# A comparison against each partition's own number, written with a repeated row in place of a scalar operand

## The chip, the cores and the metric

One Trainium2 chip, one core of it. The metric is the device time of one execution in microseconds (us); lower is better. The core has five engines that matter here: TensorE (PE, with its weight loads shown as PEld), VectorE (DVE), ScalarE (ACT), GpSimd (POOL) and SyncE (SP), and 16 DMA engines that move data between HBM and the on-chip memory SBUF. TensorE writes its results to a second on-chip memory, PSUM. Each engine runs its own instruction stream in order; they meet at semaphores.

## The reference, cut to what matters

The program is one block of a graph network over 6250 nodes of 256 features and 200000 edges, sorted by target node. It computes a layer norm, a two-layer graph attention network (layer 1: 4 heads of 128 channels; layer 2: 1 head of 256 channels), adds a linear-attention mix of the same normed input, and then a mixture of eight experts with the two best chosen for each node.

The change sits in the graph attention. For each layer and each head:

```python
h = (x @ W).reshape(n, heads, out_ch)
al_s = jnp.einsum('nhc,hc->nh', h, a_src)
al_d = jnp.einsum('nhc,hc->nh', h, a_dst)
logits = jax.nn.leaky_relu(al_s[src] + al_d[dst], NEG_SLOPE)
m = jax.lax.stop_gradient(jax.ops.segment_max(logits, dst, num_segments=n))
e = jnp.exp(logits - m[dst])
denom = jax.ops.segment_sum(e, dst, num_segments=n)
msg = h[src] * (e / denom[dst])[:, :, None]
out = jax.ops.segment_sum(msg, dst, num_segments=n)
```

So each edge needs the row `h[src]` of its source node, the term `al_d[dst]` of its target node, a running maximum over the edges of one target, and a sum over them.

## The kernel before, in words

The program runs in stages: a first stage (norm, projections, tables of the edges), walk 1 (attention layer 1), a stage that finishes layer 1, walk 2 (attention layer 2, with the work of the mix placed between its steps), a stage that finishes layer 2 and sorts nodes to experts, and the experts. Both walks are one function, `walk_pass`, called with `H=4, A=2` heads and parts in walk 1 and `H=1, A=1` in walk 2.

A walk goes over the sorted edges in 83 chunks. A chunk is `CS=10` steps of `TPS=2` tiles of 128 edges, `CT=20` tiles in all. The edges of one step belong to one window of 128 nodes. Per chunk:

- POOL (`gather`, L871) issues 20 indirect DMAs, one per tile, that fetch 128 rows of the table `h` from HBM into `ring`. The ring holds 2 chunks in walk 1 and 3 in walk 2; a gather waits until TensorE has multiplied the tiles that lay in its place before (`multiplied`). The list of row numbers, `index`, is in SBUF.
- SP loads `index`, `meta`, `win`, the resets of the scans, and `hitT` (L777): a row of 2560 place numbers (each edge's place 0 to 127 in its window), written to all 128 partitions as bf16.
- DVE turns `hitT` into one-hots (L1185, `hits_turned`): on partition w each place is compared with w, so that an element is 1 where the edge's target is node w of the window. This is the line that the change touches. It is done in place, once per chunk, one chunk ahead of its use.
- TensorE multiplies these one-hots with the target terms of the window (L944, `spread_targets`), which gives every edge its `al_d[dst]`. DVE reduces them to `dt` (L1189), and in `terms` (L1195, L1199) joins them with the source terms out of the gathered rows; this is where DVE waits for the rows of the next chunk (`rows_in`).
- Scans over the edges follow on DVE with small TensorE transposes between (L1204 to L1225), then `gaps` (L1230 to L1239), ACT's exponentials (L886), and `ratios` (L1249).
- For the sums, DVE makes the other one-hots, `hit` (L1244, `hits`), ACT and DVE scale the rows (L906, L1260), TensorE multiplies (L1047) into three PSUM buffers, and DVE adds each step into `acc` (L1277).

The operands `count` and `weight_k` of L1244 and L1260 lie in PSUM; so does `pM`, the input of L1277. L1225 (`full_max`, a scan with two inputs in SBUF) and L1155 (`bias_input`, `xb + rbias`, walk 2 only) read two operands from SBUF.

The order in one chunk's DVE stream is written by hand. Its part around the change:

```python
                    add(c, i, r, 6, at[6])
                    if n:
                        gaps(*n)
                    if later:
                        hits_turned(*later)
                    add(c, i, r, 7, at[7])
```

Here `n` is the next chunk and `later` the one after that.

Of the kernel before, what the change touches and what calls it, by code (L numbers as in the profile page):

```python
# [10 lines left out]
ALU = mybir.AluOpType  # L11
# [3 lines left out]
BF16 = mybir.dt.bfloat16  # L15
AX_X = mybir.AxisListType.X

P = 128
# [23 lines left out]
W = P  # L42
# [5 lines left out]
CT = CS * TPS  # L48
# [71 lines left out]
def spread(ap, axis, n):  # L120

    shape = list(ap.shape)
    return ap.unsqueeze(axis).to_broadcast(shape[:axis] + [n] + shape[axis:])
# [438 lines left out]
def walk_pass(nc, k, d, layer, H, A, F, attn, acc, table):  # L562
# [15 lines left out]
    AHEAD = RS * CS  # L578
    PBUF = 3
    HBUF = 3  # L580
    assert CHUNKS * CS >= STEPS and CHUNKS * CS <= SP
    assert TURN % RS == 0 and TURN % TS == 0 and TURN % IS == 0 and TURN * CS % PBUF == 0 and TURN * CGROUPS % HBUF == 0
    with ExitStack() as ctx:
        m = Memory(nc, ctx, f"walk{layer}")
# [4 lines left out]
        hitT = m.sb("hitT", [W, CT * P], BF16)  # L589
# [1 line left out]
        goal = m.sb("goal", [P, CS, 3, 2 * H], BF16)  # L591
        resets = m.sb("resets", [RK, 2, 2, P])
        through = m.sb("through", [1, 2, 2, H, CT + 1])
        reset0 = m.sb("reset0", [1, 2])
        dt = m.sb("dt", [P, CT, 2 * H])
        best = m.sb("best", [P, H, CT + 1])
        ahead_max = m.sb("ahead_max", [RK, P])
# [3 lines left out]
        carry = m.sb("carry", [RK, 2])  # L601
        pair = m.sb("pair", [P, 2, H, CT + 1])
        gap = m.sb("gap", [P, H, CT + 1])
        ratio = m.sb("ratio", [1, H])
        rescale = m.sb("rescale", [P, H])
        hit = m.sb("hit", [P, HBUF, GROUP, W])
        pM = m.ps("pM", [P, PBUF, A, 512])
        pC = m.ps("pC", [P, 512])
        pK = m.ps("pK", [P, 512])
# [69 lines left out]
        hitT_ready = m.sem("hitT_ready")  # L679
# [62 lines left out]
        def tables_ready(r):  # L742

            return tables_in[r % IS // PAIR]

        def tables_of(i, r):

            return (i * (TURN // IS) + r // IS + 1) * 32
# [10 lines left out]
        with nc.Block() as block:  # L759
# [175 lines left out]
            def _(pe):  # L935
# [98 lines left out]
                def multiply(c, i, r, s):  # L1034
# [9 lines left out]
                    for u in range(TPS):  # L1044
                        t = s * TPS + u
                        for a in range(A):
                            last = nc.tensor.matmul(pM[:, b, a, 0:WIDE], hit[:, (r * CGROUPS + g) % HBUF, t % GROUP, :],  # L1047
                                                    ring[:, r % RS, t, a * HALF_ROW:a * HALF_ROW + WIDE], start=(u == 0), stop=(u == TPS - 1))
# [29 lines left out]
            def _(dve):  # L1078
                nc.vector.tensor_copy(left[:, :, :], attn[:, :, :])
                nc.vector.tensor_copy(count, k["count"][:, 0:W])  # L1080
                nc.vector.memset(best[:, :, :], -BIG)
                nc.vector.memset(pair[:, :, :, :], 0.0)
                nc.vector.memset(row_ahead[:, :], -BIG)
# [98 lines left out]

                def hits_turned(n, i, r):
                    dve.wait_ge(place_in, (n + 1) * 16)
                    nc.vector.tensor_scalar(hitT[:, :], hitT[:, :], k["node"][0:W, 0:1], None, ALU.is_equal).then_inc(hitT_ready, 1)  # L1185

                def terms(n, i, r):
                    dve.wait_ge(spread_out, n + 1)
# [52 lines left out]
                def hits(c, i, r, g):  # L1241
                    dve.wait_ge(tables_ready(r), tables_of(i, r))
                    dve.wait_ge(multiplied, c * CS + (g + 1 - HBUF) * (GROUP // TPS) + AHEAD)
                    nc.vector.tensor_tensor(hit[:, (r * CGROUPS + g) % HBUF, :, :], spread(count, 1, GROUP), spread(meta[:, 0, r % IS, g * GROUP:(g + 1) * GROUP], 2, W),  # L1244
                                            ALU.is_equal).then_inc(hits_ready, 1)
# [33 lines left out]
                def chunk(c, i, r):  # L1279
# [34 lines left out]
                    if later:  # L1314
                        hits_turned(*later)
# [9 lines left out]
                    if mixing:  # L1325
                        mix_step(c, 9)

                hits_turned(0, 0, 0)
                terms(0, 0, 0)
                scan_tiles(0, 0, 0)  # L1330
                scan_ends(0, 0, 0)
                scan_through(0, 0, 0)
                hits_turned(1, 0, 1)
                gaps(0, 0, 0)
                hits(0, 0, 0, 0)
# [816 lines left out]
def build_program(nc, d, until=99):  # L2152
    with ExitStack() as ctx:
# [23 lines left out]
        with nc.sbuf_tensor("acc1", [P, NT, 2, 2 * P + 4], F32) as acc:  # L2177
            walk_pass(nc, k, d, 1, HEADS1, 2, F1, k["attn1"], acc, d["h1"])
            with nc.sbuf_tensor("self_share1", [P, NT, HEADS1], F32) as share, nc.sbuf_tensor("rdenom1", [P, NT, HEADS1], F32) as rdenom:
                k.update(self_share=share, rdenom=rdenom)  # L2180
                finish_layer1(nc, k, d, acc)
# [3 lines left out]
        with nc.sbuf_tensor("acc2", [P, NT, 1, D + 2], F32) as acc:  # L2185
            walk_pass(nc, k, d, 2, 1, 1, D, k["attn2"], acc, d["h2"])
            with nc.sbuf_tensor("down", [P, NEXP, HID // P, D], F32) as down:
                finish_layer2(nc, k, d, acc, down)
                expert_pass(nc, k, d, down)
# [45 lines left out]
```

## Time and profile before

| | |
|---|---|
| median of 3 runs | 5659.02 us (5653.44 to 5663.86) |
| profiled execution, its own time | 5653.59 us |
| its span, first to last instruction | 5651.8 us |
| walk 1, first to last gather | 180.31 to 2311.12 us |
| walk 2, first to last gather | 2528.79 to 4633.09 us |
| busy share of the span: PE, DVE, ACT, POOL | 77%, 54%, 53%, 65% |

The durations below come from the one profiled execution, so a sum is made against its 5653.59 us. The two walks take 4235.11 us of the span. Times of instructions are in us from the start of the span; a mean is in ns. A line "A <- B: t, n" says that the engine of A sat idle for t us in n places until B released it; "issue" stands for idle time that nothing in the profile explains.

### The profile page before, as it was taken

How to read it: one execution, taken by the hardware profiler on the slowest of the kernel's cores; microseconds unless marked ns; L12 is line 12 of the kernel's file. 1: busy time of each engine (PE TensorE's matmuls, PEld its weight loads, DVE VectorE, ACT ScalarE, POOL GpSimd, SP SyncE). 2: the span in 40 equal slices, each digit the busy share in tenths (PEclk: the TensorE clock that was granted, in tenths of full speed). 3: DMA queues.
4: the chain of work that ended last, by engine and by line, in shares of the span. 5: the costliest groups of instructions: out<-in, count | busy, mean ns of one | idle time of the engine just before them, and what ended most of it. 6: DMA issues, size and time to landing. Idle time of an engine off the chain costs nothing. (4 is left out here: it accounts for less than half of the span.)

```text
span 5651.8 us, 82730 instructions
## 1 busy us (share of the span) xinstructions
PE 4335.7 (77%) x21069; PEld 3336.5 (59%) x21069; DVE 3078.8 (54%) x8587; ACT 3010.0 (53%) x10079; POOL 3660.6 (65%) x3778
## 2 busy tenths in 40 slices
PE   7588888888888888775766667666565656899998
PEld 4466666666666666553444444444444435788887
DVE  5477777777777777654545545454454548211111
ACT  2677777777777777674545455453333334122221
POOL 0577777777777777457777777777777762344443
PEclk9789899999999998897778777787777775999999
DMA  5788878888888888435455444444556547443332
GB/s 188 236 242 242 243 234 244 241 243 241 243 243 244 240 243 238 144 119 145 138 143 143 138 144 138 143 140 140 170 159 171 159 119 238 143 129 129 127 127 74
DMA packets 427478, 1021.41 MB, mean 181 GB/s; under 512 B 115224, under 2 KB 207632, under 8 KB 426758
## 3 DMA queue, kind: packets, MB, share of 16 engines
q0 software_dynamic: 229312, 718.64, 44.4%
q1 hardware_dynamic: 197142, 296.44, 15.7%
q8 instruction: 181, 2.97, 0.2%
q14 instruction: 283, 2.32, 0.1%
q10 hardware_dynamic: 560, 1.05, 0.1%
HBM read 952.23 MB, written 65.48 MB: 180 GB/s over the span
## 5 line engine op out<-in xcount | busy, mean ns | idle before, releaser
L871 POOL DMA_INDIRECT walk_ring<-s_h,walk_index x3320 | 3200.0, 964 | 1169.5 <-issue 936.7
L1047 PE MATMUL walk_pM<-walk_ring,walk_hit 128*128 128x262 f32 (+1 forms) x9960 | 2776.8, 431 | 29.6 <-DVE acc L1275 18.0
L1047 PEld LDWEIGHTS walk_pM<-walk_ring,walk_hit 128*128 128x128 f32 x9960 | 2024.2, 211 | 449.9 <-issue 73.5
L906 ACT ACTIVATE walk_ring<-walk_ring 128x128 f32<-128x128 f32 (+1 forms) x6640 | 2134.3, 414 | 5.4
L1277 DVE TENSOR_TENSOR acc<-walk_pM,acc 128x520 f32 (+1 forms) x1494 | 834.3, 558 | 584.9 <-PE walk_pM L1047 564.4
L886 ACT ACTIVATE walk_ring<-walk_gap 128x40 f32<-128x40 f32 (+1 forms) x249 | 54.1, 259 | 1664.9 <-DVE walk_gap L1239 1664.9
L951 PE MATMUL walk_pC<-all_ident,walk_best 128*84 128x128 f32 (+1 forms) x166 | 61.7, 372 | 1032.2 <-DVE walk_best L1195 1032.2
L951 PEld LDWEIGHTS walk_pC<-all_ident,walk_best 128*84 128x84 f32 (+1 forms) x166 | 20.5, 124 | 1094.6 <-issue 1094.6
L1244 DVE TENSOR_TENSOR walk_hit<-walk_pK,walk_meta 128x512 f32<-128x512 f32 x830 | 561.1, 676 | 11.8
L2075 ACT ACTIVATE expert_hT<-expert_pH,expert_b 128x256 f32<-128x256 f32 x448 | 188.1, 471 | 594.7 <-PE expert_pH L2126 594.7
L1195 DVE TENSOR_TENSOR walk_best<-walk_ring,walk_dt 128x40 f32<-128x40 f32 (+1 forms) x249 | 47.1, 217 | 735.3 <-DMA walk_ring<-s_h,walk_index 735.2
L2126 PE MATMUL expert_pH<-expert_xT,expert_w 128*128 128x256 f32 x1792 | 397.5, 380 | 1.7 <-issue 1.7
L2138 PE MATMUL expert_pO<-down,expert_hT 128*128 x1792 | 395.9, 379 | 0.0
L2126 PEld LDWEIGHTS expert_pH<-expert_xT,expert_w 128*128 128x128 f32 x1792 | 341.4, 191 | 48.9 <-issue 2.3
L2138 PEld LDWEIGHTS expert_pO<-down,expert_hT 128*128 128x128 f32 x1792 | 336.3, 190 | 43.5
L2050 POOL DMA_INDIRECT out_dram<-expert_total,all_token_out x112 | 113.8, 1016 | 313.1 <-DVE expert_total L2092 306.8
L1260 DVE TENSOR_TENSOR walk_ring<-walk_ring,walk_pK 128x512 f32<-128x512 f32 x415 | 279.8, 674 | 0.1
L2083 DVE COPY expert_xT<-expert_pX 128x512 f32<-128x512 f32 x56 | 38.7, 692 | 361.9 <-PE expert_pX L2115 361.9
L897 ACT COPY walk_goal<-walk_target 128x24 bf16 (+1 forms) x1660 | 190.3, 199 | 39.3 <-issue 39.2
L2087 DVE TENSOR_TENSOR expert_out<-expert_pO,expert_b 128x256 f32<-128x256 f32 x112 | 47.6, 425 | 293.0 <-PE expert_pO L2138 293.0
L2045 POOL DMA_INDIRECT expert_total<-out_dram,all_token_in x112 | 107.6, 961 | 139.0 <-DMA out_dram<-expert_total,all_token_out 117.9
L2037 POOL DMA_INDIRECT expert_xin<-s_y,all_token_in x112 | 107.5, 959 | 126.4 <-POOLq L99 91.9
(320 smaller groups left out, 4030.1 us busy)
## 6 DMA issues: line engine op xcount, KB each, us to landing
walk_hitT<-s_places SPq DMA_DIRECT2D x166, 640.0 KB, 5.5
expert_w<-in_fw_dram SPq DMA_DIRECT2D x56, 1024.0 KB, 5.4
walk_ring<-s_h,walk_index POOLq DMA_INDIRECT x3320
walk_xk<-s_xT SPq DMA_DIRECT2D x98, 128.0 KB, 4.3
down<-in_fw_dram SPq DMA_DIRECT2D x8, 1024.0 KB, 11.8
s_h<-first_h_out SPq DMA_DIRECT2D x7, 1056.0 KB, 4.3
finish_rows<-s_h SPq DMA_DIRECT2D x7, 1056.0 KB, 6.2
walk_resets<-s_resets SPq DMA_DIRECT2D x82, 84.0 KB
```

What stands on the lines that cost most here:

```text
L871: pool.indirect_dma_start(ring[:, r % RS, t, :], None, table, bass.IndirectOffsetOnAxis(ap=index[:, r % TS, t:t + 1], axis=0)).then_inc(ro ...
L897: last = nc.scalar.copy(goal[:, s, :, :], target[:, at[s], :, :])
L906: last = nc.scalar.activation(row, row, ACT.Copy, scale=ring[:, r % RS, t, at + FH:at + FH + 1])
L1047: last = nc.tensor.matmul(pM[:, b, a, 0:WIDE], hit[:, (r * CGROUPS + g) % HBUF, t % GROUP, :], ring[:, r % RS, t, a * HALF_ROW:a * HALF_RO ...
L1244: nc.vector.tensor_tensor(hit[:, (r * CGROUPS + g) % HBUF, :, :], spread(count, 1, GROUP), spread(meta[:, 0, r % IS, g * GROUP:(g + 1) * G ...
L1260: nc.vector.tensor_tensor(rows, rows, spread(weight_k[:, g * GROUP:(g + 1) * GROUP], 2, FH), ALU.mult).then_inc(dve_scaled, 1)
L1277: nc.vector.tensor_tensor(to, pM[:, b, :, 0:OUT], to, ALU.add).then_inc(added, 1)
L2045: pool.indirect_dma_start(total[:, h % 4, :], None, d["out"], bass.IndirectOffsetOnAxis(ap=k["token_in"][:, h:h + 1], axis=0)).then_inc(to ...
L2050: pool.indirect_dma_start(d["out"], bass.IndirectOffsetOnAxis(ap=k["token_out"][:, h:h + 1], axis=0), total[:, h % 4, :], None, bounds_che ...
L2075: nc.scalar.activation(hT[:, t % 2, c, :], pH[:, j, c % HB, :], ACT.Gelu, bias=b1[:, e, c:c + 1]).then_inc(h_ready, 1)
L2126: last = nc.tensor.matmul(pH[:, j, c % HB, :], w1[:, t % WS, kk, c * P:(c + 1) * P], xT[:, t % 2, kk, :], start=(kk == 0), stop=(kk == DK ...
L2138: last = nc.tensor.matmul(pO[:, q, 0:D], hT[:, t % 2, c, q * P:(q + 1) * P], w2[:, e, c, :], start=(c == 0), stop=(c == HC - 1))
```

## The change

The comparison at L1185 is written with another instruction. Before, a `tensor_scalar` compares the 2560 places of a partition with one scalar per partition, taken from the column `k["node"][0:W, 0:1]` (float32, partition w holds w). After, a `tensor_tensor` compares them with a second tensor: a row of 8 bf16 elements, all equal to w, which is read again and again (320 times) by a step of 0. The row, `own_place`, is a new tile in SBUF, filled once per walk by a `tensor_copy` ahead of the walk. To make room, the tiles `reset0` and `ratio` become two parts of one tile; the instructions that use them stay the same.

```diff
     AHEAD = RS * CS
     PBUF = 3
     HBUF = 3
+    OWN = 8
...
-        reset0 = m.sb("reset0", [1, 2])
+        reset0_ratio = m.sb("reset0_ratio", [1, 2 + H])
+        reset0, ratio = reset0_ratio[:, 0:2], reset0_ratio[:, 2:2 + H]
...
-        ratio = m.sb("ratio", [1, H])
         rescale = m.sb("rescale", [P, H])
         hit = m.sb("hit", [P, HBUF, GROUP, W])
+        own_place = m.sb("own_place", [W, OWN], BF16)
...
                 nc.vector.tensor_copy(count, k["count"][:, 0:W])
+                nc.vector.tensor_copy(own_place[:, :], k["node"][0:W, 0:1].to_broadcast([W, OWN]))
...
                 def hits_turned(n, i, r):
                     dve.wait_ge(place_in, (n + 1) * 16)
-                    nc.vector.tensor_scalar(hitT[:, :], hitT[:, :], k["node"][0:W, 0:1], None, ALU.is_equal).then_inc(hitT_ready, 1)
+                    of = hitT[:, :].rearrange("w (t e) -> w t e", e=OWN)
+                    nc.vector.tensor_tensor(of, of, spread(own_place[:, :], 1, CT * P // OWN), ALU.is_equal).then_inc(hitT_ready, 1)
```

`spread(ap, axis, n)` inserts an axis of n elements with a step of 0.

## Rows read from the trace of the kernel before

**Rows 1.** The page, part 1: busy time and share of the span of each engine.
```profile
PE 4335.7 (77%) x21069; PEld 3336.5 (59%) x21069; DVE 3078.8 (54%) x8587; ACT 3010.0 (53%) x10079; POOL 3660.6 (65%) x3778
```

**Rows 2.** Windows over the two walks: span, busy us by engine, clock, DMA share.
```profile
180.31:2311.12 2130.81, 1788.51 (x8984) 1406.85 (x8985) 1545.08 (x3930) 1588.79 (x5974) 1601.09 (x1660) 0.90 0.81 242
2528.79:4633.09 2104.30, 1328.48 (x6438) 927.39 (x6438) 1030.25 (x3221) 948.72 (x2836) 1598.89 (x1660) 0.77 0.52 148
```

**Rows 3.** Timeline of a quiet stretch in walk 2, POOL and DVE: start, length.
```profile
3402.99 0.94 POOL L871 DMA_INDIRECT walk_ring<-s_h,walk_index  x1 [0.30 <-issue]
...
3403.88 0.68 DVE L1244 TENSOR_TENSOR walk_hit<-walk_pK,walk_meta 128x512 f32<-128x512 f32 x1
...
3404.24 0.95 POOL L871 DMA_INDIRECT walk_ring<-s_h,walk_index  x1 [0.31 <-issue]
```

**Rows 4.** Timeline of POOL: first and last gather of each walk (1660 each).
```profile
180.31 0.94 POOL L871 DMA_INDIRECT walk_ring<-s_h,walk_index  x1 [117.73 <-DMA walk_index<-s_index]
...
2310.17 0.94 POOL L871 DMA_INDIRECT walk_ring<-s_h,walk_index  x1 [0.30 <-issue]
...
2528.79 0.96 POOL L871 DMA_INDIRECT walk_ring<-s_h,walk_index  x1 [16.64 <-DMA walk_index<-s_index]
...
4632.14 0.95 POOL L871 DMA_INDIRECT walk_ring<-s_h,walk_index  x1 [0.30 <-issue]
```

**Rows 5.** Waits of POOL: total us, times, longest.
```profile
POOL walk_ring L871 <- issue: 936.7, 3026, 1.8
...
POOL walk_ring L871 <- PE walk_pM L1047: 98.5, 292, 2.0
```

**Rows 6.** Groups by form on DVE: busy us, mean ns, idle before.
```profile
L1277 DVE TENSOR_TENSOR acc<-walk_pM,acc 128x520 f32 x747 | 520.0, 696 | 258.4 <-PE walk_pM L1047 241.0 <-DVE acc L1277 17.4
L1277 DVE TENSOR_TENSOR acc<-walk_pM,acc 128x258 f32 x747 | 314.3, 421 | 326.5 <-PE walk_pM L1047 323.4 <-DVE acc L1277 1.7 <-issue 0.7
...
L1185 DVE TENSOR_SCALAR walk_hitT<-walk_hitT,all_node 128x2560 bf16<-128x2560 bf16 x166 | 146.9, 885 | 3.6 <-DMA walk_hitT<-s_places 3.3 <-issue 0.3
...
L1195 DVE TENSOR_TENSOR walk_best<-walk_ring,walk_dt 128x40 f32<-128x40 f32 x166 | 31.3, 230 | 223.7 <-DMA walk_ring<-s_h,walk_index 223.6
...
L1155 DVE TENSOR_TENSOR walk_xb<-walk_xb,walk_rbias 128x256 f32<-128x256 f32 x49 | 17.7, 397 | 0.0
...
L1195 DVE TENSOR_TENSOR walk_best<-walk_ring,walk_dt 128x20 f32<-128x20 f32 x83 | 15.8, 190 | 511.6 <-DMA walk_ring<-s_h,walk_index 511.6
...
L457 DVE CAST first_place_b<-first_place 128x1792 bf16<-128x1792 f32 x1 | 1.1, 1075 | 0.0
```

**Rows 7.** Timeline around L1185, once in walk 1, once in walk 2.
```profile
1249.47 0.95 POOL L871 DMA_INDIRECT walk_ring<-s_h,walk_index  x1 [0.30 <-issue]
1250.50 0.88 DVE L1185 TENSOR_SCALAR walk_hitT<-walk_hitT,all_node 128x2560 bf16<-128x2560 bf16 x1
1250.72 1.48 POOL L871 DMA_INDIRECT walk_ring<-s_h,walk_index  x1 [0.30 <-PE walk_pM L1047]
...
2741.40 1.15 POOL L871 DMA_INDIRECT walk_ring<-s_h,walk_index  x1 [0.30 <-PE walk_pM L1047]
2741.55 0.88 DVE L1185 TENSOR_SCALAR walk_hitT<-walk_hitT,all_node 128x2560 bf16<-128x2560 bf16 x1
```

**Rows 8.** All uses of hitT: ns least/median/most, first and last start us.
```profile
L1185 DVE TENSOR_SCALAR walk_hitT<-walk_hitT,all_node x166: 851/881/993, 184.2 to 4617.1; 128x2560 bf16<-128x2560 bf16 x166
```

**Rows 9.** Timeline around L1225 (walk 1) and L1155 (walk 2).
```profile
1886.38 0.95 POOL L871 DMA_INDIRECT walk_ring<-s_h,walk_index  x1 [0.30 <-issue]
...
1887.57 0.52 DVE L1225 TENSOR_TENSOR_SCAN walk_back_max<-walk_resets,walk_carry,walk_ahead_max 84x128 f32<-84x128 f32 x1
1887.63 0.95 POOL L871 DMA_INDIRECT walk_ring<-s_h,walk_index  x1 [0.30 <-issue]
...
4436.55 0.95 POOL L871 DMA_INDIRECT walk_ring<-s_h,walk_index  x1 [0.30 <-issue]
4437.37 0.72 DVE L1155 TENSOR_TENSOR walk_xb<-walk_xb,walk_rbias 128x256 f32<-128x256 f32 x2
4437.80 1.11 POOL L871 DMA_INDIRECT walk_ring<-s_h,walk_index  x1 [0.30 <-issue]
```

## The prediction

> **What bounds the kernel now.** I read the shares of the page first. TensorE looks like the bound with 77%, POOL second with 65% [rows 1]. These are means over stages, so the windows come next. The two walks hold 4235.11 us of the span, and in both POOL does exactly 1660 gathers [rows 2]. The timeline of POOL then tells what a gather costs beyond its own 0.95 us: in a quiet stretch one starts at 3402.99 and the next at 3404.24, so they follow each other every 1.25 us, whatever DVE does meanwhile [rows 3]. The floor of a walk is its count times this period: 1659 x 1.25 = 2073.75 us. From first to last gather walk 1 takes 2310.17 - 180.31 = 2129.86 us and walk 2 takes 4632.14 - 2528.79 = 2103.35 us [rows 4]. So POOL's string of gathers sets the length of both walks to within 56.1 + 29.6 = 85.7 us. The waits agree: nearly all idle time of POOL in the walks is the 0.30 us that belongs to each gather, and where TensorE is named it is 98.5 us over 292 times, 0.34 us each, hardly more than these 0.30 [rows 5]. TensorE, DVE and ACT have room. DVE itself waits for gathered rows once per chunk, 223.6 us in walk 1 and 511.6 us in walk 2 [rows 6], that is 2.7 and 6.2 us per chunk of 83.
>
> So one question decides: does the new instruction stop the gathers for longer or shorter than the old one?
>
> **What the old instruction costs the gathers.** L1185 takes 0.885 us on average [rows 6]. Around it the string breaks [rows 7]. At 1250.50 it starts 1.03 us after a gather's start; the next gather, at 1250.72, takes 1.48 in place of 0.95 us and ends 0.82 us after L1185 does. At 2741.55 it starts 0.15 us after a gather's start, and it is that gather that is stretched, to 1.15 us; it ends 0.12 us after L1185. I went through all 166 of these instructions (from 184.2 to 4617.1 us [rows 8]), each against the gather under way when it starts, and took as lost what the time from gather to gather exceeds 1.25 us by:
>
> - 62 start within the first 0.57 us of a gather's period (mean 0.193): 15.2 us lost;
> - 12 start between 0.57 and 0.72 (mean 0.665): 3.3 us;
> - 81 start between 0.72 and 1.16 (mean 0.998): 48.8 us;
> - 11 start later (mean 1.223): 3.5 us.
>
> Together 70.8 us of the 85.7. Ten of the 93 in the middle two groups lost 0.8 to 1 us more than the others. All of the 70.8 us goes away with the old instruction.
>
> **What the new instruction costs them.** It reads two operands from SBUF. The trace has instructions that do so while gathers run, and others that don't. L1244 has one of its inputs in PSUM; it runs from 3403.88 to 3404.56, over the start of a gather, which takes 0.95 us as always [rows 3]. L1155 has both inputs in SBUF; its pair ends at 4437.37 + 0.72 = 4438.09, over the start of the gather of 4437.80, and that one takes 1.11 us: it ends at 4438.91, 0.82 us after L1155, the same distance as behind the old instruction [rows 7, 9]. Where such an instruction starts less than some 0.07 us ahead of a gather, it is the one that gives way: L1225 at 1887.57 takes 0.52 us, and the gather of 1887.63 its usual 0.95 [rows 9]. L1155 and L1225 leave a gather alone that started well before them; the old instruction does not (2741.55).
>
> The Trainium skill, page "SBUF — State Buffer", section "Who interferes with whom", says the same of the first point: a DVE instruction with two SBUF inputs contends with a GpSimd instruction that reads SBUF, because its second input comes through the read interface that both share. By that rule the gather's reading of its index is what waits; the trace agrees with the stop, in the 1.11 us above, and tells nothing of the interface.
>
> This gives the sum. A free gather that starts 1.25 us after the one under way ends 1.25 + 0.946 = 2.196 us after that one's start. If the new instruction starts at s in the period and takes D, the next gather ends at s + D + 0.825. It loses s + D - 1.371 us, if s is under 1.16 or so; for a later start the second next gather is met, at s + D - 2.621.
>
> D is not in the trace: no two-input instruction with only 2-byte operands is in it. The bounds: not under the old 0.885 us, and not over what a float32 `tensor_tensor` would take for 2560 elements. L1277 takes 696 ns for 520 elements and 421 ns for 258 [rows 6], so 1.05 ns per element and 0.15 us fixed: 2.84 us. Between them: the CAST of L457 reads 1792 float32 elements in 1075 ns, L1185 2560 bf16 elements in 885 ns [rows 6]; less 0.15 us fixed that is 0.52 and 0.29 ns per element, so halving the width of the source nearly halves the time. I take half of 1.05 ns for the new instruction: 2560 x 0.525 = 1.34 us, and 0.13 us fixed, as in L1155 (397 ns for 256 elements [rows 6]). D = 1.47 us.
>
> The Trainium skill, page "VectorE: DVE Perf Modes", section "The perf-mode tier table", gives `tensor_tensor` on bf16 in SBUF two elements per cycle, 1224 ns for 2048; by it D would be an estimated 1.49 us and the sum 3 us higher. No run shown here has such a row.
>
> With the starts as they are (they follow from the landing of rows and the scans, both ahead of this instruction, so I leave them):
>
> - 62 x (0.193 + 0.099) = 18.1 us;
> - 12 x (0.665 + 0.099) = 9.2 us;
> - 81 x (0.998 + 0.099) = 88.9 us;
> - 11 x (1.223 + 1.47 - 2.621) = 0.8 us.
>
> That is 117.0 us, 46.2 more than the 70.8 that go. The early starts cost as before, the late ones 0.6 us more each, which is just the longer D.
>
> With D = 0.885 us the same sum gives 43.6 us (27 us gained, 5626); with D = 2.84 us 344 us (273 lost, 5927).
>
> **The other edits.** DVE's own queue grows by 0.585 us per chunk. Behind L1185 wait the additions of steps 7 to 9, `ratios`, and the first one-hots and scaling of the next chunk, and for these TensorE's first product of it. All that is hidden by DVE's later wait for gathered rows at L1195, 2.7 us per chunk in walk 1 and 6.2 in walk 2: I take nothing. Were that cover gone in walk 1, it would cost 83 x 0.585 = 48.6 us. The filling of `own_place` is two small instructions in the program, ahead of a walk's first rows; the merged tile changes no instruction. Nothing for both.
>
> The forecast is 5653.6 + 46.2 = 5700 us. The profiled execution lies 5.4 us under the median of the runs, inside their spread of 10 us, so I don't correct for it. Its own range: D from 1.40 to 1.55 us gives 35 to 59 us more; starts spread evenly over the period would give some 34; the ten long losses, if they stay, 10. So 5685 to 5725.
>
> **The rivals.**
>
> *The gathers run through (faster).* If the new instruction doesn't stop a gather at all, the 70.8 us are gained: 5583 us. For it: the gather under way is left alone by L1155 and L1225, and only the part at a gather's start is at stake. Against it: the stretched gather of 4437.80, and the second operand is read for the whole of the instruction. The Trainium skill, in the same section of "SBUF — State Buffer", says that a `tensor_tensor` was seen not to stall DMAs, since making descriptors needs the write interface (which it calls inferred); by that rule this rival would be right, and the 1.11 us speaks against it. Chance 0.13. The point from which the sign turns is D = 1.17 us: each 0.1 us of D is worth 15.5 us, from 155 starts.
>
> *One element at a time (much slower).* If the repeated row of 8 keeps the instruction at the rate of float32, D is 2.84 us and the time 5927 us. For it: no 2-byte row with two inputs in the trace, and rows of only 8 elements; against it: the halving seen in one-input instructions. Chance 0.07.
>
> *No difference.* The stop is the same in kind, but shorter than I reckon (D near 1.17 us, or a second operand that is read only part of the time, or starts that move early in the period): 5654 us. Chance 0.06.
>
> **How the numbers follow.** A measurement of this kernel can tell about 0.2%, 11 us, from no change. Forecast 0.74 (5685 to 5725), gathers run through 0.13, one element at a time 0.07, no difference 0.06. Slower is 0.74 + 0.07 = 0.81, same 0.06, faster 0.13. The range leaves out the first and second rivals, 0.20 together, and takes in the case of no difference and an error of 20 us above the forecast's range: 5645 to 5745.
>
> **What would show it.** L1185's successor takes 1.47 us in its row (bounds 0.885 and 2.84). Gathers that begin under it end 0.82 us after it, and none is stretched by an instruction that begins early within it. First to last gather grows by about 29 us in walk 1 and 17 us in walk 2 (the same sum over the starts of each walk), while DVE's wait at L1195 stays above zero. The forecast is wrong if gathers that begin under the new instruction take 0.95 us, if the starts within the period move, or if POOL begins to wait for TensorE for more than 0.34 us a time.

## The result, and the profile after

The changed kernel takes 5731.45 us (median of 4 runs, 5728.76 to 5737.93), the kernel before 5657.66 us (4 runs). The ratio is 1.0131, 95% interval 1.0116 to 1.0147: 73.8 us slower, where 46 us were forecast. That is 31 us over the 5700 of the forecast and 6 us over its own range (5685 to 5725), inside the wider 5645 to 5745. The profiled execution is the slowest of the four, 5737.93 us.

The windows over the two walks of the changed kernel, us of span, then busy us of PE, PEld, DVE, ACT and POOL, answer to [rows 2]:

```profile
179.70:2355.20 2175.50, 1808.29 (x8983) 1400.18 (x8984) 1597.27 (x3930) 1589.35 (x5975) 1636.77 (x1660) 0.91 0.80 237
2573.50:4716.30 2142.80, 1302.49 (x6438) 911.13 (x6438) 1076.77 (x3223) 950.04 (x2836) 1636.68 (x1660) 0.77 0.51 146
```

The walks grew by some 45 and 38 us (these windows are cut within 0.5 us of the first and the last gather), the rest of the span by next to nothing. DVE is busy 52 us more in walk 1 and 47 us more in walk 2, and POOL 36 and 38 us more, with as many gathers. First and last gather of each walk give the lengths that answer to [rows 4]:

```profile
180.13 0.95 POOL L873 DMA_INDIRECT walk_ring<-s_h,walk_index  x1 [117.80 <-DMA walk_index<-s_index]
...
2354.56 0.95 POOL L873 DMA_INDIRECT walk_ring<-s_h,walk_index  x1 [0.30 <-issue]
...
2573.85 1.02 POOL L873 DMA_INDIRECT walk_ring<-s_h,walk_index  x1 [16.35 <-DMA walk_index<-s_index]
...
4715.43 0.95 POOL L873 DMA_INDIRECT walk_ring<-s_h,walk_index  x1 [0.30 <-issue]
```

That is 2174.43 us for walk 1 (44.6 more, where some 29 were forecast) and 2141.58 us for walk 2 (38.2 more, where 17 were), 82.8 us together. The groups by line on POOL say in which form it lies. First the gathers of the kernel before, then those after (busy us, mean ns, idle before them):

```profile
L871 POOL DMA_INDIRECT walk_ring<-s_h,walk_index x3320 | 3200.0, 964 | 1169.5 <-issue 936.7 <-DMA walk_index<-s_index 134.4 <-PE walk_pM L1047 98.5
```

```profile
L873 POOL DMA_INDIRECT walk_ring<-s_h,walk_index x3320 | 3273.8, 986 | 1178.2 <-issue 928.7 <-DMA walk_index<-s_index 134.1 <-PE walk_pM L1049 115.4
```

73.8 us more in the gathers themselves, 8.7 us more between them. The new instruction, all its uses and its group by form:

```profile
L1189 DVE TENSOR_TENSOR walk_hitT<-walk_hitT,walk_own_place x166: 1455/1484/1529, 183.8 to 4700.3; 128x2560 bf16<-128x2560 bf16 x166
```

```profile
L1189 DVE TENSOR_TENSOR walk_hitT<-walk_hitT,walk_own_place 128x2560 bf16<-128x2560 bf16 x166 | 246.4, 1485 | 3.2 <-DMA walk_hitT<-s_places 2.8 <-issue 0.2
...
L1199 DVE TENSOR_TENSOR walk_best<-walk_ring,walk_dt 128x40 f32<-128x40 f32 x166 | 31.4, 230 | 215.7 <-DMA walk_ring<-s_h,walk_index 215.7
...
L1199 DVE TENSOR_TENSOR walk_best<-walk_ring,walk_dt 128x20 f32<-128x20 f32 x83 | 15.8, 190 | 562.3 <-DMA walk_ring<-s_h,walk_index 562.3
```

It takes 1.485 us, against 1.47 forecast. DVE still waits for rows once per chunk, 2.6 and 6.8 us on average, as in [rows 6]. And the timeline of POOL and DVE around it, three times:

```profile
1212.53 0.95 POOL L873 DMA_INDIRECT walk_ring<-s_h,walk_index  x1 [0.30 <-issue]
1213.13 1.48 DVE L1189 TENSOR_TENSOR walk_hitT<-walk_hitT,walk_own_place 128x2560 bf16<-128x2560 bf16 x1
1213.78 1.66 POOL L873 DMA_INDIRECT walk_ring<-s_h,walk_index  x1 [0.30 <-issue]
...
2739.59 0.95 POOL L873 DMA_INDIRECT walk_ring<-s_h,walk_index  x1 [0.31 <-issue]
2739.73 1.48 DVE L1189 TENSOR_TENSOR walk_hitT<-walk_hitT,walk_own_place 128x2560 bf16<-128x2560 bf16 x1
2740.85 1.18 POOL L873 DMA_INDIRECT walk_ring<-s_h,walk_index  x1 [0.30 <-issue]
...
4334.51 1.18 POOL L873 DMA_INDIRECT walk_ring<-s_h,walk_index  x1 [0.30 <-issue]
...
4335.91 1.48 DVE L1189 TENSOR_TENSOR walk_hitT<-walk_hitT,walk_own_place 128x2560 bf16<-128x2560 bf16 x1
4335.99 2.21 POOL L873 DMA_INDIRECT walk_ring<-s_h,walk_index  x1 [0.30 <-issue]
```

The gather of 1213.78 ends at 1215.44, 0.83 us after L1189 (1214.61), the one of 2740.85 at 2742.03, 0.82 us after it. The gather under way at 2739.59 keeps its 0.95 us, where the old instruction stretched the one of 2741.40 in [rows 7]. It is not this one alone: in walk 2 the 32 of these instructions that begin within 0.57 us of a gather's start add 0.1 us in all to the period of that gather, where 43 of the old ones added 8.4 us. The third case is the costliest kind: the gather of 4334.51 is stretched already, the instruction begins 1.40 us after its start and 0.08 us ahead of the next, and this one takes 2.21 us.

### The profile page after: what moved, and what is told of

It is laid out like the page before. It is cut to its first block and busy times, and to the rows that moved or that the text cites. A ratio compares the mean times of both kernels' runs of the same rounds, so it can differ in the third digit from the quotient of the medians.

```text
span 5736.2 us, 82732 instructions
## 1 busy us (share of the span) xinstructions
PE 4332.7 (76%) x21069; PEld 3315.7 (58%) x21069; DVE 3176.8 (55%) x8589; ACT 3010.8 (52%) x10079; POOL 3735.2 (65%) x3778
## 5 line engine op out<-in xcount | busy, mean ns | idle before, releaser
L873 POOL DMA_INDIRECT walk_ring<-s_h,walk_index x3320 | 3273.8, 986 | 1178.2 <-issue 928.7
L1049 PE MATMUL walk_pM<-walk_ring,walk_hit 128*128 128x262 f32 (+1 forms) x9960 | 2775.9, 429 | 57.0 <-DVE walk_ring L1264 21.2
L1189 DVE TENSOR_TENSOR walk_hitT<-walk_hitT,walk_own_place 128x2560 bf16<-128x2560 bf16 x166 | 246.4, 1485 | 3.2 <-DMA walk_hitT<-s_places 2.8
```

The costliest lines, as they stand in the source:

```text
L873: pool.indirect_dma_start(ring[:, r % RS, t, :], None, table, bass.IndirectOffsetOnAxis(ap=index[:, r % TS, t:t + 1], axis=0)).then_inc(ro ...
L1189: nc.vector.tensor_tensor(of, of, spread(own_place[:, :], 1, CT * P // OWN), ALU.is_equal).then_inc(hitT_ready, 1)
```

## The experiments

Theory A is the prediction's: a gather that begins while DVE runs an instruction with two SBUF inputs ends 0.825 us after that instruction, so it loses start + length - 1.371 us. Theory B is that the place of the operands does not matter: the instruction is 0.6 us longer, DVE is late for TensorE, and TensorE for the buffers that the gathers need. Each run was timed in three rounds beside runs of the kernel before on the same chip.

| run | second operand, length of L1185's successor | us | ratio, 95% interval | gathers busy, us |
|---|---|---|---|---|
| before | scalar, 0.885 us | 5657 to 5663 | | 3200.0 |
| after | row in SBUF, 1.485 us | 5731.45 | 1.0131 (1.0116 to 1.0147) | 3273.8 |
| e1_row_in_psum | row in PSUM, 1.48 us | 5611.56 | 0.9907 (0.9891 to 0.9924) | 3144.7 |
| e2_two_inputs_in_4 | row in SBUF, 4 x 0.485 us | 5635.92 | 0.9949 (0.9932 to 0.9965) | 3165.5 |
| e3_scalar_in_4 | scalar, 4 x 0.39 us | 5617.56 | 0.9912 (0.9896 to 0.9929) | 3151.7 |
| e4_longer_queue | scalar, 0.89 us, and two idle instructions of 0.29 us | 5668.66 | 1.0013 (1.0002 to 1.0023) | 3194.9 |
| e5_fill_alone | scalar | 5661.25 | 1.0007 (0.9997 to 1.0017) | 3198.8 |
| e6_other_place | row in SBUF, 1.49 us | 5705.13 | 1.0078 (1.0062 to 1.0095) | 3260.8 |
| e7_psum_other_place | row in PSUM, 1.49 us | 5624.6 | 0.9940 (0.9922 to 0.9957) | 3144.7 |
| e8_psum_float32_column | column in PSUM, 2.81 us | 5604.34 | 0.9902 (0.9886 to 0.9919) | 3144.6 |
| e9_sbuf_float32_column | column in SBUF, 2.82 us | 5946.47 | 1.0501 (1.0484 to 1.0519) | 3487.1 |
| e10_psum_later_place | row in PSUM, 1.48 us | 5624.77 | 0.9923 (0.9907 to 0.9940) | 3145.5 |

The last column needs a floor to be read against: 3320 free gathers of 0.946 us are 3140.7 us. What a run has above it is called its stretch here.

**The row in PSUM.** From the changed kernel:

```diff
+        own_row = pK[:, W + CT:W + CT + OWN // 2]
...
                 nc.vector.tensor_copy(own_place[:, :], k["node"][0:W, 0:1].to_broadcast([W, OWN]))
+                dve.drain()
+                nc.vector.tensor_copy(own_row, own_place[:, :].bitcast(F32))
...
-                    nc.vector.tensor_tensor(of, of, spread(own_place[:, :], 1, CT * P // OWN), ALU.is_equal).then_inc(hitT_ready, 1)
+                    nc.vector.tensor_tensor(of, of, spread(own_row.bitcast(BF16), 1, CT * P // OWN), ALU.is_equal).then_inc(hitT_ready, 1)
```

> The changed kernel, with the repeated row of 8 bf16 elements in PSUM in place of SBUF; nothing else differs, so the instruction keeps one SBUF input and should keep its length (1.48 us) if the row's place doesn't change its rate. Theory A (a two-input instruction with both inputs in SBUF stops the gathers that begin under it): no gather is stopped, the 70.9 us that the old instruction lost are gained and nothing is lost: 5658 - 71 = 5587 us, up to 5600 with some 10 us of waits for TensorE in walk 1. Theory B (the 0.6 us more in DVE's queue make TensorE late, and through its buffers the gathers): as the changed kernel, 5731 us. If the instruction falls to one element at a time (2.8 us), A still says under 5640 us, B over 5731.

Measured: 5611.56 us, 120 us under the changed kernel. The instruction kept its length, so B, which asks for 5731, is out. The gathers are within 4 us of their floor:

```profile
L874 POOL DMA_INDIRECT walk_ring<-s_h,walk_index x3320 | 3144.7, 947 | 1177.2 <-issue 950.7 <-DMA walk_index<-s_index 133.3 <-PE walk_pM L1050 93.1
```

It is 12 us slower than A's 5587 to 5600. What is left between gathers lies in walk 1 alone: some 18 us before the ninth and eleventh gather of a chunk (before: 10.5), and some 15 us of late starts that come at about every hundredth gather, the fourteenth of every fifth chunk. Here is one, with 1.80 us of idle time ahead of a gather that itself takes its usual time:

```profile
700.47 0.95 POOL L874 DMA_INDIRECT walk_ring<-s_h,walk_index  x1 [0.30 <-issue]
703.22 0.94 POOL L874 DMA_INDIRECT walk_ring<-s_h,walk_index  x1 [1.80 <-issue]
```

**In four pieces.** From the changed kernel, and likewise the `tensor_scalar` of the kernel before with `part = CT * P // 4`:

```diff
-                    nc.vector.tensor_tensor(of, of, spread(own_place[:, :], 1, CT * P // OWN), ALU.is_equal).then_inc(hitT_ready, 1)
+                    part = CT * P // OWN // 4
+                    for q in range(4):
+                        to = of[:, q * part:(q + 1) * part, :]
+                        last = nc.vector.tensor_tensor(to, to, spread(own_place[:, :], 1, part), ALU.is_equal)
+                    last.then_inc(hitT_ready, 1)
```

> The changed kernel, with the 2560 elements compared by four tensor_tensor of 640 each (about 0.47 us each, 1.9 us in all). Theory A: only the piece that lies over a gather's start can stop it, for 0.35 us at most and some 0.14 us on average, in six of ten starts; one and a half starts fall under the four pieces: some 21 us in all, so about 5608 us (5600 to 5630). Theory B: DVE's queue is 0.4 us longer still than in the changed kernel: over 5731 us, about 5780.

> The kernel before, with its tensor_scalar split into four of 640 elements (0.38 us each, 1.5 us in all). Theory A with what the trace of before shows (a gather is also stopped in its second half by this instruction): each piece stops a gather for a quarter of a microsecond at most: 25 to 40 us lost in place of 70.9, so 5612 to 5627 us. Theory B: 0.65 us more in DVE's queue, so about as slow as the changed kernel, 5731 us.

Measured: 5635.92 and 5617.56 us, both faster than before although both make DVE's queue longer than it was; that is against B twice. The gathers are stretched by 3165.5 - 3140.7 = 24.8 us in the first (21 expected) and 11.0 us in the second (25 to 40 expected). The first is 28 us slower than expected all the same. Its trace has 22 us of waits before the ninth and eleventh gather, 12 more than before, and 13 us of late starts, which the expected time had let go; the kernel before beside it was 4 us slower too.

**A longer queue alone.** From the kernel before:

```diff
+        idle = pK[:, W + CT:W + CT + 2 * W]
...
                     nc.vector.tensor_scalar(hitT[:, :], hitT[:, :], k["node"][0:W, 0:1], None, ALU.is_equal).then_inc(hitT_ready, 1)
+                    for q in range(2):
+                        nc.vector.tensor_scalar(idle[:, q * W:(q + 1) * W], count, 1.0, None, ALU.mult)
+                    dve.drain()
```

> The kernel before, with two idle tensor_scalar from PSUM to PSUM (128x128 float32) and a drain behind L1185: DVE's queue is some 0.55 us longer per chunk, as in the changed kernel, and nothing more is read or written in SBUF. Theory A: 5658 us, up to 5670 with the waits for TensorE that a later DVE brings in walk 1. Theory B: 5731 us, as the changed kernel.

Measured: 5668.66 us, 6.7 us over the kernel before (1 to 13 by the interval). As A. The addition that follows in DVE's order starts 1.54 us after the start of the comparison, 0.74 us later than before (0.80); in the changed kernel it is 0.61 us later (1.40). So the queue was lengthened by somewhat more than the change does.

**The tiles alone.** The changed kernel with the line of `tensor_scalar` back:

> The changed kernel with its tensor_scalar back in place: the filling of the row and the merged tile alone. Theories A and B both: as the kernel before, 5658 us within 10. A time near 5731 us would say that the tiles, not the instruction, made the loss.

Measured: 5661.25 us, 4.4 us over, interval across 1. The tiles cost nothing that can be told.

**Another place in DVE's order, row in SBUF and in PSUM.** In `chunk` the call behind `gaps` goes, and `terms` gets it:

```diff
-                    if later:
-                        hits_turned(*later)
...
                     dve.drain()
+                    if later:
+                        hits_turned(*later)
                     dve.wait_ge(rows_in[r % RS], rows_of(i, r))
```

> The changed kernel (row in SBUF), with the comparison moved in DVE's order from behind the gaps to just ahead of the wait for the next chunk's rows, where DVE stands idle for 2.7 us (walk 1) and 6 us (walk 2) per chunk: the instruction is as long, but nothing waits behind it. Theory A: the gathers go on losing start + 1.48 - 1.371 us each time, with other starts than before; at evenly spread starts 105 us, so 5658 - 71 + 105 = 5692 us, and anywhere from 5610 to 5780 where the starts bunch; its own trace must give the loss from its own starts by that formula to within 10 us. Theory B (the queue): the loss goes away, 5658 us or less.

> The row in PSUM (5612 us) and the comparison in that other place as well. Theory A, with the queue as a small second cost: no gather stopped, and the waits for TensorE in walk 1 fall from 18 us to about 10: 5595 to 5610 us. If the waits for TensorE have nothing to do with DVE's queue: 5612 us.

Measured: 5705.13 us in SBUF. Its own starts (83 in either walk) and lengths, put into start + length - 1.371 us, give 60.2 us lost in walk 1 and 57.5 in walk 2, if those that start less than 0.05 us ahead of a gather are taken to give way; what the gathers lost by their own periods is 59.1 and 56.7 us. With the instruction in DVE's idle time the stretch of the gathers stays, 120 us for 133 at the old place: B is out here too, as the cause of the loss. The waits between gathers did fall with the move, though: before the ninth and eleventh gather to 3.5 us, from 19.7 in the changed kernel, and the late starts to 4.5 us, from 13. In PSUM it takes 5624.6 us, 13 us slower than at the old place (18 us by the two ratios), against what was expected: the waits before the ninth and eleventh gather were 23 us, not fewer.

**A column of one float32 element, in PSUM and in SBUF.** From the kernel before; the two differ in one operand:

```diff
-                    nc.vector.tensor_scalar(hitT[:, :], hitT[:, :], k["node"][0:W, 0:1], None, ALU.is_equal).then_inc(hitT_ready, 1)
+                    nc.vector.tensor_tensor(hitT[:, :], hitT[:, :], own_column.to_broadcast([W, CT * P]), ALU.is_equal).then_inc(hitT_ready, 1)
```

with `own_column = pK[:, W + CT:W + CT + 1]`, filled once from `k["node"][0:W, 0:1]`; the second run has `k["node"][0:W, 0:1].to_broadcast([W, CT * P])` in its place.

> The kernel before, with a tensor_tensor against one float32 element per partition in PSUM, read 2560 times: one SBUF input, but 2.8 us long if it goes at one element at a time. Theory A: no gather stopped however long it is; what is left is DVE's queue, 2 us longer per chunk than before: the 0.58 us longer queue cost 7 us, so some 25 us here, 5612 + 20 = 5630 us. Theory B: far over 5731 us, about 5900.

> The twin of the run with a float32 column in PSUM (2.81 us, 5604 us): the same tensor_tensor against one float32 element per partition, but read from SBUF. If the place of the second operand decides (theory A), each one of 2.81 us stops a gather for start + 2.81 - 1.371 us, some 2.0 to 2.2 us each: 166 x 2.1 = 349 us, so 5658 - 71 + 349 = 5936 us, with up to 25 us more from DVE's queue (5900 to 5980). If the length or DVE's queue decided: 5604 us, as the twin.

Measured: 5604.34 and 5946.47 us. Timelines of POOL and DVE, first with the column in PSUM, then in SBUF:

```profile
1106.90 0.95 POOL L872 DMA_INDIRECT walk_ring<-s_h,walk_index  x1 [0.30 <-issue]
1107.90 2.81 DVE L1187 TENSOR_TENSOR walk_hitT<-walk_hitT,walk_pK 128x2560 bf16<-128x2560 bf16 x1
1108.15 0.95 POOL L872 DMA_INDIRECT walk_ring<-s_h,walk_index  x1 [0.30 <-PE walk_pM L1048]
1109.40 0.94 POOL L872 DMA_INDIRECT walk_ring<-s_h,walk_index  x1 [0.30 <-issue]
1110.65 0.95 POOL L872 DMA_INDIRECT walk_ring<-s_h,walk_index  x1 [0.30 <-issue]
```

```profile
850.10 0.95 POOL L871 DMA_INDIRECT walk_ring<-s_h,walk_index  x1 [0.30 <-issue]
850.86 2.82 DVE L1185 TENSOR_TENSOR walk_hitT<-walk_hitT,all_node 128x2560 bf16<-128x2560 bf16 x1
851.35 3.15 POOL L871 DMA_INDIRECT walk_ring<-s_h,walk_index  x1 [0.30 <-PE walk_pM L1047]
854.80 0.94 POOL L871 DMA_INDIRECT walk_ring<-s_h,walk_index  x1 [0.30 <-PE walk_pM L1047]
```

This pair settles it. The same instruction with the same length: in PSUM it runs over three gather starts and none of them moves, in SBUF the gather of 851.35 is held to 854.50, 0.82 us after the instruction (853.68). 342 us lie between the two runs (339 by their ratios, each beside its own kernel before), from the place of one operand, and the busy time of the gathers differs by as much, 3487.1 - 3144.6 = 342.5 us. The formula gives 353.8 us from the starts and lengths of all 166 in SBUF. The gathers that came next lost 336.4 us; with the periods of the gathers under way, which hold the late starts, it is 354.0 us. That this last sum meets the formula so closely is in part chance. And the kernel with 2.81 us in PSUM is the fastest of all, 53 us under the kernel before. DVE's longer queue does make TensorE late there: it waits 126.5 us for rows that DVE scales (21.2 us in the changed kernel). The gathers don't feel it: before the ninth and eleventh they wait 9 us, for 10.5 in the kernel before. B has nothing left.

**A later place, row in PSUM.** The same call, behind `add(c, i, r, 8, at[8])`.

> The row of 8 in PSUM (5612 us), with the comparison behind the ninth addition, so that the weights and one-hots of the next chunk no longer stand behind it in DVE's queue. If the waits for TensorE in walk 1 (18 us there, 10 us before the change) come from this queue, they fall to about 10 us: 5600 to 5606 us. If not: 5612 us.

Measured: 5624.77 us, 13 us slower than at the old place (9 us by the two ratios, whose intervals overlap); the waits before the ninth and eleventh gather came to 27 us. So with the row in PSUM these waits don't come from what stands behind this instruction in DVE's queue, and of the four kernels with an operand in PSUM the one with the longest instruction has the least of them (the column, 9 us). What sets them is open. The mean granted TensorE clock of walk 1 runs the other way in these four, 0.90, 0.90, 0.92 and 0.96 of full speed for 27, 23, 18 and 9 us; that it is the cause is not shown.

## Why the prediction was right, and where its size was off

*What bounds the walks.* Right. Kernels with gathers at 0.947 us are the fast ones whatever DVE does, and the added stretch of the gathers, 73.8 of the 82.8 us by which the walks grew, is the loss in the main.

*The new instruction stops a gather that begins under it, until 0.82 us past its end, and not the one under way.* Right, and shown by the pair of columns. The Trainium skill, page "SBUF — State Buffer", section "Who interferes with whom", has two sentences here. One says that a DVE instruction with two SBUF inputs contends with a GpSimd instruction that reads SBUF: these runs bear out that it holds up the gathers, and do not show that it is their reading of the index that waits. The other says that a `tensor_tensor` was seen not to stall DMAs: here one does, by the 342 us between the two columns.

*The length, 1.47 us.* Measured 1.485. The Trainium skill, page "VectorE: DVE Perf Modes", section "The perf-mode tier table", led to an estimate of 1.49 us for a row in SBUF, and the trace agrees; it puts a `tensor_tensor` with any PSUM operand at one element per cycle, and there the measurement decides otherwise: 1.48 us with the bf16 row in PSUM.

*The sum over the starts.* This is the term that was mis-sized: 117.0 us forecast, 139.0 us lost in the profile after, by the same count of periods. I had left the starts as they were. The four groups kept their size, 59, 11, 83 and 13 for 62, 12, 81 and 11, at nearly the same means, but the starts themselves moved: 97 of the 166 by more than 0.2 us against the same chunk before, and the early ones went from 19 to 27 in walk 1 and from 43 to 32 in walk 2. That the groups held over both walks together is luck. Three groups came near what was reckoned (23.0, 8.2 and 91.6 us for 18.1, 9.2 and 88.9); the last lost 16.1 us in place of 0.8. Of the 139.0 us, 122.5 lie in the gather that comes next, of which the formula speaks (15.7, 7.4, 85.4 and 14.0); the other 16.4 lie in the period under way, most of them late starts, of which below.

In the last group I had taken every start later than 1.16 us to let the next gather pass. But several of these starts lie in a gather that is already stretched, so that its successor begins later too, and the line at which DVE gives way lies closer to the gather than I drew it: L1189 at 4335.91, 0.08 us ahead, holds the gather to 2.21 us. Eleven of the 13, all in walk 2, do the same, 0.08 to 0.09 us ahead, and cost 1.27 us each. They are 14.0 us of the 21 by which walk 2 grew more than forecast. I had taken the line from L1225, which gives way 0.06 us ahead; this instruction, in e6_other_place, still held a gather from 0.055 us ahead and gave way from 0.039. In the profile after only the one at 3405.03, 0.01 us ahead, gave way:

```profile
3405.03 1.53 DVE L1189 TENSOR_TENSOR walk_hitT<-walk_hitT,walk_own_place 128x2560 bf16<-128x2560 bf16 x1
3405.04 0.95 POOL L873 DMA_INDIRECT walk_ring<-s_h,walk_index  x1 [0.30 <-issue]
3406.29 1.09 POOL L873 DMA_INDIRECT walk_ring<-s_h,walk_index  x1 [0.30 <-issue]
```

*The ten long losses.* I had put them down to the old instruction and let them go with it. They are the late starts of about every hundredth gather of walk 1, and they stay: 13.7 us before, 13.0 after, some 15 with the row in PSUM at the old place. So not all of the 70.8 us was there to be gained. In the kernel before, the gather behind such a start was not stretched, which tells it from the others:

```profile
1223.60 0.88 DVE L1185 TENSOR_SCALAR walk_hitT<-walk_hitT,all_node 128x2560 bf16<-128x2560 bf16 x1
...
1225.31 0.94 POOL L871 DMA_INDIRECT walk_ring<-s_h,walk_index  x1 [1.67 <-issue]
```

*The cover of DVE's longer queue, taken at nothing.* A longer queue alone, by 0.74 us, cost 6.7 us (1 to 13). In the profile after, the waits before the ninth and eleventh gather of a chunk in walk 1 are 19.7 us for 10.5. Whether the queue makes these 9.2 us is open: moving the instruction into DVE's idle time lowered the waits to 3.5 us with the row in SBUF, but with the row in PSUM, where no gather is stopped, the same move raised them from 18 to 23.

*The rest.* In this one execution quiet gathers follow every 1.252 us and not 1.250, which is 6 us over the 3100 of them, about what it lies over the median. Together: 139.0 - 71.6 (lost before, by the same count) = 67.4, and 9.2 and 6.0, make 82.6 of the 82.8 us.

*The rivals.* The gathers did not run through, the instruction went at two elements where float32 has one, and the difference was clear.

## What to carry to other kernels

Where a string of indirect DMAs on POOL sets the time, cost a VectorE instruction by what it does to the gathers, not by its own length: 2.81 us with one operand in PSUM cost them nothing, 1.485 us with both in SBUF cost 129 us over 166 times (3273.8 us of gathers, against 3144.7 with the row in PSUM). Before replacing an instruction beside such a string, look for one already in the trace whose operands lie like the new one's, and read the gather that begins under it. If two inputs must be compared element by element, put the small one in PSUM: the two versions that do so at the old place beat the kernel before, by 0.9% to 1.0%. The old instruction in four pieces does as well (0.9%).

## What the runs showed of the hardware that was not expected

A `tensor_tensor` of bf16 with its second operand, a row of 8, in PSUM runs as fast as with it in SBUF (1.480 and 1.485 us for 2560 elements); with a float32 column it takes 2.81 us from either memory, twice as long less the fixed part. Four `tensor_scalar` of 640 elements in place of one of 2560 stretch the gathers by 11 us where the one stretched them by 59, for some 0.4 us more of DVE's busy time per chunk (1576.0 and 1545.1 us in walk 1). And in walk 1, not in walk 2, about every hundredth gather starts late by up to 1.7 us, whatever the operands, though with the row in SBUF and the instruction ahead of the wait for rows such starts came to 4.5 us only; why is open.
